# Splitting the second image pair for a convolution one piece per step, and ordering its stores and loads image by image

## The diff under test

DVE: `gather(7)` goes from the end of step 2 to its regular place in step 3. The four pieces of the second pair's split, which stood two at the end of step 2 and one each at the end of steps 3 and 4, now stand one each at the end of steps 3, 4, 5 and 6, image 2's first piece first. ACT: `part(1, 0, ...)` of both images stays at the end of step 1; `part(1, 1, ...)` goes from the end of step 2 (both images) to the ends of step 4 (image 2) and step 5 (image 3). SP: the stores of image 2 are followed by the load of chunk (1, 0, 0), and only then come the stores of image 3 and the load of chunk (1, 0, 1); before, both images were stored ahead of both loads.

```diff
-            for b in (2, 3):
-                store_padded(b)
-                store_parts(b)
             for th in range(2):
                 for b2 in range(2):
+                    if th == 0:
+                        store_padded(2 + b2)
+                        store_parts(2 + b2)
                     sp_.wait_ge(tiled, 8 * th + 4 * b2 + 4)
                     sp_.wait_ge(tiled9, 8 * th + 4 * b2 + 4)
                     load_chunk(1, th, b2)
...
-                if s in (1, 2):
-                    for b2 in range(2):
-                        part(1, s - 1, b2)
+                if s == 1:
+                    part(1, 0, 0)
+                    part(1, 0, 1)
+                if s in (4, 5):
+                    part(1, 1, s - 4)
...
-                if s >= 1 and s not in (2, 3):
+                if s >= 1 and s != 2:
                     gather(2 * s + 1)
...
-                if s == 2:
-                    gather(7)
-                    split(1, 0)
-                if s in (3, 4):
-                    split(1, 1, (s - 3,))
+                if 3 <= s < 7:
+                    split(1, (s - 3) // 2, ((s - 3) % 2,))
                 u = unit_after(s - 4)
                 if u is not None and u < 5:
                     finish(u)
```

## What the kernel has to compute

```python
xn = layernorm(x, ln1_scale, ln1_bias)
hidden = einsum('nhwc,co->nhwo', xn, w_hidden)              # 16 -> 192
qkv = conv3x3(hidden, w_qkv, padding='SAME')                # 192 -> 192
q, k, v = split(qkv, 3)                                     # 64 channels each
out = irfft2(rfft2(patches(q)) * rfft2(patches(k)))         # 8x8 patches, 2 heads
out = v * layernorm(out, ln2_scale, ln2_bias)
return einsum('nhwc,co->nhwo', out, w_out) + x              # 64 -> 16
```

## Where the time went without the edit

| | |
|---|---|
| median of 3 runs | 220.53 us (220.47 to 221.62) |
| the profiled execution | 220.6 us, of which its span is 218.8 us |
| PE busy | 205.2 us (94% of the span) |
| DVE busy | 158.2 us (72%) |
| ACT busy | 131.7 us (60%) |
| POOL busy | 78.2 us (36%) |
| DMA | 20.86 MB, mean 95 GB/s |

### Its profile

How to read it: one execution, slowest core, us unless ns; L and a number is a source line. 1 busy time by engine, 2 the same in 40 slices (tenths; PEclk the granted TensorE clock), 3 DMA queues, 4 the chain that set the end, 5 groups by cost and what they waited for, 6 DMA issues and landing times.

```text
span 218.8 us, 4503 instructions
## 1 busy us (share of the span) xinstructions
PE 205.2 (94%) x1716; PEld 129.9 (59%) x1716; DVE 158.2 (72%) x293; ACT 131.7 (60%) x270; POOL 78.2 (36%) x71
## 2 busy tenths in 40 slices
PE   7979999997999899999969999999999999999993
PEld 3368825674467547867537665757565657665560
DVE  2997524459964991868887876898669886788695
ACT  2647488516384852775756767575756575667471
POOL 1360740002240000000437544753466347544642
PEclk9999999999999999999999999999999999999999
DMA  6950000000000049999998299999990000000002
GB/s 215 305 148 0 12 15 6 23 3 4 0 3 0 0 126 226 227 189 186 197 188 200 76 208 200 184 173 189 184 170 0 24 27 0 1 0 28 0 3 72
DMA packets 26002, 20.86 MB, mean 95 GB/s; under 512 B 5126, under 2 KB 24598, under 8 KB 25878
## 3 DMA queue, kind: packets, MB, share of 16 engines
q1 hardware_dynamic: 25388, 20.01, 46.9%
q10 hardware_dynamic: 592, 0.56, 1.0%
HBM read 16.39 MB, written 4.02 MB: 93 GB/s over the span
## 4 chain that ended last, share of the span: by engine, by line
PE 70%; DVE 16%; ACT 4%; DMA 4%; issue 2%; SPq 2%; DVEq 0%; ACTq 0%
PE psum L1356 26%; PE psum L1369 12%; PE psum L1389 6%; PE psum L1299 4%; PE psum L1173 3%; DMA zp<-padded 3%; PE psum L1409 2%; DVE xc L863 2%; PE psum L1207 2%; ACT arena L707 2%; PE psum L1187 2%; DVE st L859 2%; PE psum L1307 2%; DMA xt<-x 2%; PE psum L1217 2%
## 5 line engine op out<-in xcount | busy, mean ns | idle before, releaser
L1356 PEld LDWEIGHTS psum<-wc,tile 128*128 128x128 f32 (+1 forms) x376 | 50.7, 160 | 25.3 <-issue 16.4
L1356 PE MATMUL psum<-wc,tile 128*128 128x192 f32 (+1 forms) x376 | 59.8, 309 | 2.4 <-ACT x L773 1.9
L608 POOL TENSOR_TENSOR zp<-zp,ln 128x512 f32<-128x512 f32 x14 | 17.9, 1277 | 84.2 <-DVE zp L1043 84.2
L1299 PE MATMUL psum<-arena,wdw 102*128 102x512 f32 x48 | 22.2, 597 | 1.3 <-ACT arena L345 1.3
L1008 DVE TENSOR_TENSOR arena<-psum,arena 128x1024 f32<-128x1024 f32 x15 | 18.3, 1220 | 2.4 <-ACT arena L780 2.4
L791 ACT ACTIVATE zp<-zp 128x512 f32<-128x512 f32 x15 | 9.5, 630 | 16.1 <-DVE zp L1023 16.0
L609 POOL TENSOR_TENSOR zp<-zp,ln 128x512 f32<-128x512 f32 x14 | 18.6, 1325 | 1.1
L773 ACT COPY spec<-psum 128x768 f32<-128x768 f32 x16 | 12.7, 792 | 9.8 <-PE psum L1356 9.8
L641 ACT ACTIVATE sq<-xc 128x512 f32<-128x512 f32 x12 | 7.7, 638 | 15.9 <-DVE xc L863 15.9
L1037 DVE TENSOR_REDUCE stat<-zp 128x8 f32<-128x512 f32 x15 | 10.3, 686 | 9.5 <-ACT zp L791 9.5
L1017 DVE TENSOR_REDUCE stat<-psum 128x8 f32<-128x512 f32 x15 | 10.4, 690 | 8.8 <-PE psum L1389 8.4
(11 more groups left out here) (155 smaller groups left out, 364.7 us busy)
## 6 DMA issues: line engine op xcount, KB each, us to landing
arena<-padded SPq DMA_DIRECT2D x12, 393.0 KB, 11.0
arena<-parts SPq DMA_DIRECT2D x12, 196.5 KB, 9.8
arena<-padded SPq DMA_DIRECT2D x6, 262.0 KB, 11.0
arena<-padded SPq DMA_DIRECT2D x8, 195.0 KB, 4.9
wq<-w_qkv SPq DMA_DIRECT2D x1, 1296.0 KB, 11.8
padded<-tr SPq DMA_DIRECT2D x4, 264.0 KB, 2.1
parts<-tr SPq DMA_DIRECT2D x3, 346.5 KB, 3.2
out<-xt SPq DMA_DIRECT2D x8, 128.0 KB, 1.8
```

The source lines that it names most:

```text
L608: pool_link(pool.tensor_tensor(y, y, along(0), ALU.mult))
L1299: last = mm(bank[4 + t4][:, :], wdw[:, dy].rearrange("p x h -> p (x h)"), uw[0:KW, 4 * t4:4 * t4 + 4, 2 * g:2 * g + 2, dy:dy + S], start=( ...
L1356: last = mm(bank[conv_base(n) + a][:, HID * h:HID * h + HID], stationary[:, n % 2, 2 * h + a, :], moving, start=first and h == 0, stop=not ...
```

## Measured

Faster: a run takes 0.74% less time than it did.

Over 10 runs each, taken in turn on one chip, the changed kernel takes 219.49 us (218.86 to 220.14) and the kernel before 221.07 us (220.20 to 222.18): ratio 0.9926, 95% interval 0.9898 to 0.9955. That is 1.6 us faster, between the forecast (0.7) and the rival in which the load is in time (1.9), and just above the forecast's own range of gains (0 to 1.5). A second series gave 0.9925 (0.9896 to 0.9955). The profiled execution took 220.14 us, with a span of 218.3 us, against 220.6 and 218.8 before.

What follows compares the result with a forecast made beforehand. The loop was taken as bound by PE's own work, busy for 94% of the span. Removing step 3's gap gains 2.18 us, less 1.0 in step 7 and 0.5 in step 8: 0.7, from 220.53 to 219.8 us, range 219.0 to 220.5.

Steps and rivals of the forecast that it cites:

- the rival in which the load is in time: Step 7: chunk (1, 0, 0) lands by 141.6, so the gain is 1.9 us, 218.6 us; chance 0.33.
- The gap of step 3: PE's wait of 1.95 us before step 3's odd convolution goes, and the product comes earlier: 2.18 us gained.
- The pieces: DVE's subtractions in steps 3 to 6: no cost in 3 to 5; step 6's makes step 7's sum 0.5 us late.
- The landing: Chunk (1, 0, 0) lands at 142.6, 13.2 us behind the store: PE loses 1.0 us in step 7, 0.5 in step 8.
- The fourth image: SP's load of chunk (1, 0, 1) follows at about 144, lands near 156; gather 20, due at 157.0, isn't held up.
- The sum: Whole kernel: 2.18 - 1.0 - 0.5 = 0.7 us gained, 219.8 us; this forecast was given 0.49.
- the late load at 2 us or more: Step 7: the load lands 2 us late or more; at 145.1 the time is 222.4 us; chance 0.15.
- The rival in which the gap stays: Step 3: gather 7 late, the wait moves to it, half of the 2.18 us left: 220.9 us; chance 0.03.

Runs made afterwards that it cites:

- taps-first run: Changed kernel with SP issuing the loads of the float32 taps ahead of the store of the parts: 218.60 us, ratio 0.988; repeated, 219.07 us, ratio 0.9886.
- image by image: Changed kernel with the four pieces at the same places, image 2's two in steps 3 and 4, image 3's in 5 and 6: 218.91 us, ratio 0.9887.
- gather 8 late: Taps-first kernel with DVE's gather 8 moved behind the product of step 3: 218.69 us, ratio 0.9872; once more, 218.62 us, ratio 0.9879.

## Afterwards

### Why the prediction was right, and what it left out

- **The gap of step 3.** Forecast 2.18, measured 2.19; the odd convolution started 4.76 us after the inverse of step 2 (112.83 - 108.07), forecast 4.77 (112.60 - 107.83). Right.
- **The pieces.** Forecast at no cost in steps 3 to 5, and 0.5 us for the sum of step 7. Measured: 0.86 each, none felt by PE; the sum of step 7 was due at 136.72 + 1.13 = 137.85 and started at 138.03, 0.2 late.
- **The landing.** Forecast 13.2 us behind the store of the parts. Gather 16 started at 142.91, 13.22 after 129.69. PE lost 1.0 us to the wait itself (1.12 up to the inverse) and 0.40 in step 8; forecast 1.0 and 0.5. The taps-first run shows that the bytes ahead of the last loads set it. The Trainium skill, "DMA: Bandwidth & Descriptors", Specifications, gives about 358 GB/s for one core. That was not reached here either: from 133 to 141 us the DMAs moved 198 to 203 GB/s, 313 in the last 2 us before the landing, and the whole sequence was as slow as before.
- **The fourth image.** Its loads were issued at 144.04, forecast about 144, and gather 20 had no wait. Right.
- **The sum.** Forecast 0.7; 0.67 from step 2 to step 8 of the two traces, 0.5 between the two spans. Timed it is 1.6.

The step that fell short stands in its first paragraph: "a change of DVE's order can give back that gap and little more". It priced the gap by its length in an execution whose clock had stayed at 1.0. In about half of the executions the clock falls behind the gap, which costs another 1.57 us; 23 of 48 times that is 0.75 us on average, and 0.67 + 0.75 = 1.4 of the 1.6 measured. The series that repeated the changed kernel splits its gain the same way: the seven executions of the kernel before without a fall have a median of 220.64, which is 0.63 above the changed kernel's 220.01, and the eight with one have 222.34. Over all series the first of these differences is 0.89 (220.70 and 219.81), so some 0.2 us are not accounted for, within the interval. The three times shown before the forecast had one of this kind among them, by its time (221.62 beside 220.47 and 220.53; their clocks are not on record), and the median hid it. The PE wait of 1.0 us that the change makes in step 7 has no such price in any of 21 executions.

So the mechanism was right and one term was left at nothing: the clock behind the gap. That the time came out within the range had some luck in it. The base of 220.53 happened to be a time without the fall, and the changed kernel doesn't fall, so the difference that the sum took was the right one for the time and the wrong one for the gain. The forecast also gave 0.55 to a change of at most 0.5% and 0.36 to a faster one, for which it named the load being in time. The measured 0.74% (0.45 to 1.02) is on the faster side, with the load late.

The rival in which the load is in time was wrong for the changed kernel, and so was the late load at 2 us or more; the first of them came true in the taps-first kernel, whose 2.0 us between profiled executions (220.6 and 218.63) is near the 1.9 worked out there. The rival in which the gap stays was wrong too. Nothing had been said of gather 8. In the trace before, its load landed at 110.66 (101.26 + 9.4), and the gather, shifted by 2.18 us, would come at 112.24: 1.6 us to spare. That this landing moves by more than that, to 113.25 in the latest case, only further executions showed.

Open is why single executions of the kernels that have no such gap (one each of image by image, taps first and gather 8 late, of 29) show a mean clock of 0.991 to 0.992 again. The one of image by image is the 222.07, some 3 us above the others of its kernel, twice what the fall costs. None of them was a profiled one.

### What to carry to other kernels

Work that must be done by a far deadline, as a store ahead of a load, can be cut into pieces as large as the idle time of a regular step, but then look at the queue behind it: what doesn't depend on the last piece (here two thirds of the load) goes ahead of it. Work out the price of an idle gap of PE from more than one execution; if the times fall into two groups, look at the granted clock behind the gap before the gap's length is taken for its worth. When a stall is taken away, all that follows comes earlier by as much, and each load that had not much more than that to spare is the next to be late; how much it needs shows only over several executions.

### What the runs showed of the hardware that was not expected

After PE's 1.95 us gap the granted clock was at its lower level, 1.2 GHz, for some 3.5 us in the profiled execution of that kind, and about half of the executions show the mean clock that goes with it. After the 6.82 us wait in the run with DVE's half alone, all four executions show it (0.973 or 0.974), and the clock came back only some 6.5 us after PE had begun again at 150.75: between the inverses of steps 7 and 8 this cost 2.35 us on top of the wait itself. With PE filled through the gap (12 executions), and in the kernel with a wait of 1.0 us (21), no execution showed it; three of 29 of the other kernels without the gap did, for a reason that stays open.
